# A graph-attention layer with residual and layer norm: the largest neighbour weight over 128 partitions by a TensorE turn and a VectorE maximum, where GpSimd's operation over partitions stood

## The diff under test

GpSimd no longer reduces `size_top` over the partitions nor compares it. TensorE turns the column of 128 numbers into a row of one partition in PSUM, after its last matmul; VectorE takes the maximum of that row and compares it, between the statistics of the last graph's tiles 2 and 3. The flag is now written on partition 0 alone, which is the part that the engines read.

```diff
@@ gpsimd, whole(run) @@
                 batches(pool, batch, run)
-                if run == 0:
-
-                    pool.wait_ge(size_top_done, 1)
-                    pool.partition_all_reduce(size_all[:, :], size_top[:, :], P, bass.bass_isa.ReduceOp.max
-                                              ).then_inc(size_all_done, 1)
-                    pool.wait_ge(size_all_done, 1)
-                    pool.tensor_scalar(wide_flag[:, :], size_all[:, :], WIDE, None, ALU.is_ge).then_inc(wide_done, 1)
-
                 residual(q_last, 1, 0)
@@ tensor, whole(run) @@
                 batches(pe, batch, run)
-
+                if run == 0:
+
+                    pe.wait_ge(size_top_done, 1)
+                    pe.transpose(xT_ps[0:1, 0, 0:P], size_top[:, :], ident[:, :]).then_inc(size_row_done, 1)
@@ vector, whole(run) @@
                 last_stats(*last, 2, run)
+                if run == 0:
+                    dve.wait_ge(size_row_done, 1)
+                    dve.tensor_reduce(size_all[0:1, :], xT_ps[0:1, 0, 0:P], AX.X, ALU.max).then_inc(size_all_done, 1)
+                    dve.wait_ge(size_all_done, 1)
+                    dve.tensor_scalar(wide_flag[0:1, :], size_all[0:1, :], WIDE, None, ALU.is_ge).then_inc(wide_done, 1)
                 last_stats(*last, 3, run)
```

More of the change, by code:

```diff
@@ L137, in gat_resnorm @@
         size_top_done = sem("size_top_done")
+        size_row_done = sem("size_row_done")
         size_all_done = sem("size_all_done")
```

## The program it belongs to

```python
def _L0_gnn_ref(h, adj, adj_weight, W, a):
    B, N, D = h.shape
    Wh = jnp.matmul(h, W)
    Wh = Wh.reshape(B, N, H, F).transpose(0, 2, 1, 3)          # H, F = 16, 64
    Wh1 = jnp.matmul(Wh, a[:, :, :F, :])
    Wh2 = jnp.matmul(Wh, a[:, :, F:, :])
    e = jax.nn.leaky_relu(Wh1 + Wh2, negative_slope=ALPHA)
    mask = (adj == 0)[:, None, :, :]
    att = jnp.where(mask, NEG_INF, e)
    att = jax.nn.softmax(att, axis=-1)
    att = att * adj_weight[:, None, :, :]
    h_prime = jnp.matmul(att, Wh)
    h_prime = h_prime.transpose(0, 2, 1, 3).reshape(B, N, H * F)
    return jax.nn.elu(h_prime)

# x: (32, 512, 1024) f32, adj: (32, 512, 512) int32, entries 0 and 1
x = _layernorm(x + _L0_gnn_ref(x, adj, adj, L0_gnn_W, L0_gnn_a), axis=-1)
```

## Where the time went without the edit

| what | value |
| --- | --- |
| time, median of 3 runs (lowest to highest) | 1971.22 us (1970.17 to 1972.18) |
| time of the slowest of these runs, beside the span of the profiled execution | 1972.18 us, 1972.2 us |
| TensorE matmul busy | 1895.2 us, 96% of the span |
| VectorE busy | 1616.3 us, 82% |
| ScalarE busy | 1173.0 us, 59% |
| GpSimd busy | 646.1 us, 33% |
| mean granted TensorE clock | 0.992 |

### One profiled run, no edit

The page is one execution under the profiler, slowest core; times in us unless marked ns, Lnnn a source line. Parts: engine busy times, 40 slices in busy tenths (PEclk is TensorE's granted clock), DMA queues, the critical chain, the costliest instruction groups (busy, mean ns, idle before and its releaser), DMA issues.

```text
span 1972.2 us, 27306 instructions
## 1 busy us (share of the span) xinstructions
PE 1895.2 (96%) x8208; PEld 1538.2 (78%) x8208; DVE 1616.3 (82%) x2799; ACT 1173.0 (59%) x1583; POOL 646.1 (33%) x650
## 2 busy tenths in 40 slices
PE   8999999999999999999999999999999999999993
PEld 7877787777877778877778877778777788777782
DVE  6878887888888888878888888888888888888875
ACT  6555665566655566655666655666655666555653
POOL 0232332333333233333334333333332343333343
PEclk9999999999999999999999999999999999999996
DMA  7454544445444545444454445454444554445531
GB/s 222 112 123 141 140 120 120 120 141 138 130 124 122 140 134 138 130 120 120 141 138 132 131 122 134 141 138 120 130 119 134 141 137 127 120 130 141 139 97 55
DMA packets 389488, 256.28 MB, mean 130 GB/s; under 512 B 338128, under 2 KB 338128, under 8 KB 389328
## 3 DMA queue, kind: packets, MB, share of 16 engines
q1 hardware_dynamic: 389456, 255.91, 47.0%
HBM read 105.91 MB, written 67.11 MB: 88 GB/s over the span
## 4 chain that ended last, share of the span: by engine, by line
PE 35%; DVE 21%; DMA 11%; issue 11%; POOL 10%; ACT 8%; SPq 3%; DVEq 1%; ACTq 0%; POOLq 0%
PE units L445 20%; PE units L469 15%; DMA turning<-turning 9%; ACT turning L527 5%; POOL rstd L355 4%; DVE xT_lo L665 4%; DVE wh_lo L688 3%; DVE prod L693 3%; POOL var_eps L352 3%; ACT wh_hi L575 2%; DMA x_sb<-in_x 2%; DVE seen L711 2%; SPq L245 2%; DVE stats L815 2%; POOL shift L361 1%
## 5 line engine op out<-in xcount | busy, mean ns | idle before, releaser
L445 PE MATMUL units<-w_hi,xT_hi 128*128 128x512 f32 x2048 | 798.3, 390 | 2.1 <-DVE w_lo L909 2.1
L445 PE MATMUL units<-w_hi,xT_lo 128*128 128x512 f32 x2048 | 798.2, 390 | 0.0
L445 PE MATMUL units<-w_lo,xT_hi 128*128 128x512 f32 x2048 | 798.2, 390 | 0.0
L445 PEld LDWEIGHTS units<-w_hi,xT_hi 128*128 128x128 f32 x2048 | 385.1, 188 | 82.8 <-DVE xT_lo L665 2.5
L445 PEld LDWEIGHTS units<-w_hi,xT_lo 128*128 128x128 f32 x2048 | 385.0, 188 | 80.7
L445 PEld LDWEIGHTS units<-w_lo,xT_hi 128*128 128x128 f32 x2048 | 385.1, 188 | 80.4
L469 PE MATMUL units<-wh_hi,adjT 128*128 128x512 f32 x1024 | 411.7, 402 | 36.7 <-DVE v_sb L796 20.9
L345 POOL TENSOR_TENSOR x_sb<-p_sb,x_sb 128x1024 f32<-128x1024 f32 x127 | 329.7, 2596 | 311.0 <-DVE p_sb L805 310.6
L469 PE MATMUL units<-wh_lo,adjT 128*128 128x512 f32 x1024 | 405.3, 396 | 0.0
L352 POOL TENSOR_TENSOR var_eps<-mean_var,eps 128x1 f32<-128x1 f32 x128 | 83.3, 650 | 962.8 <-DVE mean_var L826 962.8
L665 DVE TENSOR_TENSOR xT_lo<-x_joined,xT_hi 128x512 fp32r<-128x512 f32 x252 | 303.0, 1245 | 0.4
(11 more groups left out here) (55 smaller groups left out, 1366.4 us busy)
## 6 DMA issues: line engine op xcount, KB each, us to landing
x_sb<-in_x SPq DMA_DIRECT2D x128, 512.0 KB, 3.4
out<-x_sb SPq DMA_DIRECT2D x128, 512.0 KB, 2.6
adj_int<-in_adj SPq DMA_DIRECT2D x128, 256.0 KB, 2.8
v_sb<-in_W SPq DMA_DIRECT2D x8, 256.0 KB, 6.5
x_sb<-in_W SPq DMA_DIRECT2D x8, 256.0 KB, 7.1
adjT_b<-adj_b SPq DMA_TRANSPOSE x128, 2.5
turning<-turning SPq DMA_TRANSPOSE x126, 4.5
p_sb<-in_a SPq DMA_DIRECT2D x1, 1024.0 KB, 10.3
```

The costliest lines, as they stand in the source:

```text
L445: mm = pe.matmul(bank, xs[:, t % 2, k, :], ws[:, k, cols(c)], start=(k == 0 and i == 0), stop=(k == K - 1 and i == 2))
```

## Timing with the edit

The edit saved 0.51% of the run time.

The changed kernel takes 1961.61 us (median of 4 runs, 1958.17 to 1964.15) against 1971.31 us for the kernel before (4 runs, 1970.17 to 1972.18): a ratio of 0.9949, 95% interval 0.9934 to 0.9963, or 9.7 us, with 7 to 13 us inside the interval.

The account below looks back on a forecast made before the run. TensorE was taken to bound the whole span, but GpSimd the part behind the last matmul. Terms: 10.1 + 1.5 - 0.6 = 11.0 us, so 1971.2 - 11.0 = 1960.2 us, range 1957.5 to 1963.0.

Parts of the forecast that it names:

- main step: Behind the last matmul, GpSimd's operation and flag delay the last graph's residual additions; the change takes 13.5 us off GpSimd.
- 1.5 us for fewer collisions: In the last graph, GpSimd's norm factors and third addition collide less with VectorE's ELU: 0 to 2 us, say 1.5, saved.
- The 0.6 us for the new VectorE instructions: Maximum over 128 numbers, compare and one wait between them, ahead of the last statistics, add about 0.6 us to VectorE's chain.
- TensorE's turn of the column into a row: Behind TensorE's last matmul, the added turn was claimed to be hidden; no time was added for it.
- The stretch behind the last norm: The norm, store and flag reads behind the last statistics were claimed to stay as they were.
- the head of the chain: VectorE's statistics of the last graph's tile 0 begin at about 1940.4 instead of 1950.52, 10.1 us earlier.
- The way to the other side: GpSimd's idle 13 us belong to its next work and stay, VectorE's 0.6 us are added: 1971.8 us; within 0.2% had 0.04.

## Afterwards

### Why the prediction was right in its main step, and which of its terms were off

The prediction said that the operation of GpSimd that takes the maximum of 128 numbers over the partitions, 0.38 us in the records, in truth held GpSimd for 13.5 us with the flag behind it, that the last graph's residual additions stood behind it on the path to the end, and that about 11.0 us would come off: 1960.2 us. Measured were 1961.61 us, a ratio of 0.9949 [0.9934, 0.9963] to the kernel before.

- **The main cause** is this stall of GpSimd on the path that ends last. With the operation taken out and nothing put in its place (GpSimd then compares the 128 numbers as they are) the kernel took 1961.02 us against 1971.83, ratio 0.9945 [0.9929, 0.9962], and the stretch from the last matmul to the end fell from 34.0 to 23.1 us. With only the new TensorE and VectorE instructions put in, and GpSimd's operation kept, it took 1970.07 us, ratio 0.9991 [0.9981, 1.0000], and the stall stayed.
- **What the stall is.** The profile shows 5.7 us of idle time ahead of the operation and 7.2 us ahead of the next ordinary instruction, both with no engine to wait for. It is not a wait for data: the column that the operation reads was ready at 1930.58 (1930.42 + 0.16, the line below), 4 us before GpSimd came to it. Two such operations in succession started 0.48 us apart, with the same 5.8 and 7.2 us around the pair; one more such operation at the start of the kernel left 5.9 and 7.2 us around the later one; and with the operation taken out the compare that had stood behind the 7.2 us had no idle time ahead of it. So it is a price for the change from ordinary instructions to this operation and back, neither of each use nor of the first use alone. Between the early and the later one lay both ordinary instructions and 1.9 ms, and which of the two brought the 5.9 us back isn't separated. The Trainium skill (GPSIMD Engine Reference, 2.1 Instruction dispatch) says that the first call to a freshly loaded kernel pays for loading its code into the cores' instruction memory, approximately 6 us, with no visible instruction in a profile. The 5.7 us on the way in are near that figure. That it is code loading, in either direction, stays inferred: no record names a load, and in the 7.2 us of the way back (1940.7 to 1947.9) the trace has not one DMA packet. That the price comes around this operation, once for a pair of them, is shown.

```profile
1930.42 0.16 DVE L863 TENSOR_REDUCE size_top<-size_max 128x1 f32<-128x4 f32 x1
```

- **Why 10 and not 13.5 us came off.** The prediction said that VectorE, busy with scaling the last tile, would become the limit. It did: the last graph's first statistics followed the scaling without idle time, and began 12.34 us after the last matmul before and 2.14 us after the change, 10.2 us against 10.1 predicted.
- **The step that failed: 1.5 us for fewer collisions** of GpSimd's additions with VectorE's ELU. That size was given, not worked out. VectorE's chain from the first statistics to the last aggregate, without the new instructions, took 11.96 us before (the prediction has 11.95) and 11.30 us with the operation taken out, so 0.66 us came off. They came mainly from another place: before, the ELU of tile 2 waited 0.70 us for ScalarE's exponential (first line below), and that wait is gone. The collision stayed. The ELU of tile 3 began at 1938.75, 0.2 us behind GpSimd's third addition (1938.56 to 1940.90), and took 3.23 us, where the ELU of tile 2 took 1.17 us. In the kernel before it was 3.01 us, begun 0.4 us behind that addition (second line below). In both traces it ended 1.08 us after the addition did, which is about an ELU's own time, so it waited for the whole of the addition. By the Trainium skill (SBUF — State Buffer, SBUF: two separate sides) VectorE and GpSimd share one pair of ports under an exclusive lock, which a VectorE instruction with two SBUF inputs takes too when the GpSimd instruction reads SBUF. Both do so here, and the trace agrees. The earlier start shifted both engines nearly alike, so nothing pulled the two instructions apart.

```profile
1952.75 1.27 DVE L805 SCALAR_TENSOR_TENSOR p_sb<-p_sb,v_sb 128x1024 f32<-128x1024 f32 x1 [0.70 <-ACT p_sb L588]
...
1954.96 2.34 POOL L345 TENSOR_TENSOR x_sb<-p_sb,x_sb 128x1024 f32<-128x1024 f32 x1
```

- **The 0.6 us for the new VectorE instructions** were too many: in the trace they move the last statistics by 0.34 us (0.46 behind the start of the aggregate instead of 0.12). TensorE's turn of the column into a row is hidden, as the prediction said: 0.27 us, 12 us before the row is read.
- **The stretch behind the last norm** (store, reading of the flag, stop) was taken as unchanged and was 7.26 instead of 7.02 us in the two traces. It was 6.93 to 7.25 us in the five other kernels in which the norm is the last work, so this may be scatter. Together: 10.20 + 0.66 - 0.34 - 0.24 = 10.28 us, against the 10.27 us by which the end shortened.
- **The rest between 10.3 and the measured 9.7 us** is inside the interval. Unchanged graphs scatter: 24 runs of the kernel before on one chip lay between 1968.8 and 1974.1 us, and the two profiles differ by 5.5 us ahead of the last matmul. That these 5.5 us aren't a gain of the change is seen from the medians: less 1.8 us (what the time is above the span) and less the end, 1971.31 leaves 1935.5 and 1961.61 leaves 1936.1 us. The measured time lies 1.4 us above the forecast. About 0.7 of it is the error of the sum: 0.84 too much for collisions and 0.24 behind the last norm, less 0.26 for the new instructions and 0.1 for the head of the chain, which erred the other way. The rest is scatter between runs.
- **The way to the other side**, that the stall belongs to whatever GpSimd does next, fell with the trace after: the residual addition starts as soon as the last norm factor is done. No row of the kernel before stood against it, so the small chance that the prediction gave it was a judgement.
- **Moving the operation to the end would not have done it.** With the operation and its compare moved behind the last norm factors, the last norm ended 10.9 us earlier, but the flag came 13.4 us after the last factor and the end 5.9 us after the flag: 1972.33 us, ratio 1.0002 [0.9992, 1.0011]. No other place was tried.

### What to carry to other kernels

Read the idle time on both sides of a GpSimd instruction of another kind than its neighbours, and not its recorded duration: here 0.38 us stood for 13 us. Where such an instruction stands on the path to the end, look for another path through other engines; here a turn on TensorE, which had nothing left to do, and a maximum on VectorE cost 0.34 us of the path. Then count the gain only up to the next engine that is busy (here VectorE, 3.3 us short of the full 13.5), and when two runs differ in a part that nobody changed, compare from marks inside the traces.

### What the runs showed of the hardware that was not expected

- GpSimd idles 5.7 to 5.9 us before the operation over partitions and 7.0 to 7.4 us before the next ordinary instruction, in the six traces that have it near the end. At the start of the kernel the way in took 11.05 us. The DMA engines were busy for some 0.9 of the first 20 us there; whether that made it longer isn't shown.
- An unused tile in SBUF moved the time of matmuls. One tile of 128 x 1 numbers, allocated ahead of the tile that holds the turned adjacency and of all tiles after it, took the mean of the aggregation's matmuls from 402 and 396 to 400 and 393 ns, 5.5 us over 2048 of them, and the kernel from 1972.53 to 1968.22 us (ratio 0.9978 [0.9968, 0.9987]). The kernel with the operation done twice had the same tile and the same 400 and 393 within 1 ns. Kernels without an added tile lay at 815.3 to 818.6 us for these matmuls, against 811.1 and 811.5; one with two such tiles lay at 815.4. Which tile's place does it stays open. For a change worth some tenths of a per cent, an added tile can hide its price: doing the operation twice looked 0.23% faster.
- With the operation moved behind the last norm factors, it took 5.9 us from the written flag until all engines had read it, skipped the second pass and stopped (one trace).
